# Attention values by seven block products through memory, output projection in units of four heads, low parts on VectorE one unit later

**Profile.** How to read it: one execution, slowest core, us unless ns; L and a number is a source line. 1 busy time by engine, 2 the same in 40 slices (tenths; PEclk the granted TensorE clock), 3 DMA queues, 4 the chain that set the end, 5 groups by cost and what they waited for, 6 DMA issues and landing times.

```text
span 1729.6 us, 33218 instructions
## 1 busy us (share of the span) xinstructions
PE 1619.7 (94%) x11596; PEld 1290.1 (75%) x11596; DVE 1179.9 (68%) x1981; ACT 676.9 (39%) x1316; POOL 920.2 (53%) x679
## 2 busy tenths in 40 slices
PE   4999999986999999999799999998799999999865
PEld 3788887875888888878678888886688888888521
DVE  6766677757666666676677777666776666666576
ACT  4555555542322322223555555553222232322311
POOL 3788888875333234312298888887244333232012
PEclk9999999997999999999999999999899999999998
DMA  2111111122110011102211111112111110110798
GB/s 103 50 49 49 49 49 49 49 84 75 37 49 29 32 49 49 36 13 74 73 49 49 49 49 52 57 49 98 37 49 49 36 49 25 36 49 1 198 233 220
DMA packets 39281, 107.08 MB, mean 62 GB/s; under 512 B 3776, under 2 KB 3904, under 8 KB 39232
## 3 DMA queue, kind: packets, MB, share of 16 engines
q1 hardware_dynamic: 38800, 105.39, 20.5%
q10 hardware_dynamic: 432, 1.05, 0.2%
HBM read 98.04 MB, written 8.39 MB: 62 GB/s over the span
## 4 chain that ended last, share of the span: by engine, by line
PE 83%; DVE 6%; DMA 3%; issue 2%; POOL 2%; SPq 2%; ACT 1%; DVEq 0%; POOLq 0%; ACTq 0%
PE ps L551 34%; PE ps L717 20%; PE ps L686 19%; PE ps L701 6%; DMA xim<-x_scratch 2%; PE ps L572 2%; SPq L359 1%; DVE yacc L1163 1%; POOL acc L448 1%; DVE sc L1021 1%; PE ps L650 1%; DMA raw<-wvo 1%; DVE pt L1153 0%; POOL pt L488 0%; SPq L367 0%
## 5 line engine op out<-in xcount | busy, mean ns | idle before, releaser
L448 POOL TENSOR_TENSOR acc<-acc,sq 128x512 f32<-128x512 f32 x248 | 361.5, 1479 | 78.5 <-ACT sq L819 78.3
L686 PE MATMUL ps<-wv,hTh 128*128 128x512 f32 x1024 | 364.8, 400 | 9.8 <-POOL wv L425 9.8
L897 ACT ACTIVATE oh<-ps,bvp 128x128 fp32r<-128x128 f32 x512 | 159.6, 363 | 507.6 <-PE ps L701 507.5
L422 POOL TENSOR_TENSOR woh<-raw,ones 128x1024 fp32r<-128x1024 f32 x32 | 62.1, 1941 | 512.7 <-PE ps L717 511.0
L1173 DVE SCALAR_TENSOR_TENSOR ol<-ps,cst,oh 128x128 fp32r<-128x128 f32 x512 | 155.9, 346 | 233.3 <-ACT oh L897 232.2
L717 PE MATMUL ps<-woh,oh 128*128 128x512 f32 x512 | 224.8, 439 | 25.3 <-DVE ol L1173 25.3
L686 PEld LDWEIGHTS ps<-wv,hTh 128*128 128x128 f32 x1024 | 195.7, 191 | 55.0 <-POOL wv L425 9.9
L551 PE MATMUL ps<-tTh,wsh 128*128 128x512 f32 x512 | 202.0, 395 | 8.1 <-DVE tTl L1026 5.6
L686 PE MATMUL ps<-wv,hTl 128*128 128x512 f32 x512 | 204.3, 399 | 0.0
L717 PE MATMUL ps<-wol,oh 128*128 128x512 f32 x512 | 203.5, 397 | 0.0
L551 PE MATMUL ps<-tTh,wsl 128*128 128x512 f32 x512 | 201.2, 393 | 0.0
(11 more groups left out here) (130 smaller groups left out, 2842.3 us busy)
## 6 DMA issues: line engine op xcount, KB each, us to landing
raw<-wqk SPq DMA_DIRECT2D x64, 512.0 KB, 3.5
raw<-wvo SPq DMA_DIRECT2D x64, 512.0 KB, 3.5
xim<-x_scratch SPq DMA_DIRECT2D x64, 256.0 KB, 14.8
sc<-x SPq DMA_DIRECT2D x2, 2048.0 KB, 10.1
yacc<-x SPq DMA_DIRECT2D x2, 2048.0 KB, 9.0
xg<-x_scratch SPq DMA_DIRECT2D x16, 256.0 KB, 14.6
out<-zo SPq DMA_DIRECT2D x16, 256.0 KB, 13.7
x_scratch<-yacc SPq DMA_DIRECT2D x1, 2048.0 KB, 7.4
```

Of the source, the lines that this page charges most:

```text
L422: nc.gpsimd.tensor_tensor(hi, raw[s][:, 0:PIECE], ones[:, 0:1].to_broadcast([P, PIECE]), ALU.mult).then_inc(s_cut, 1)
L448: nc.gpsimd.tensor_tensor(a, a, sq[m][:], ALU.add).then_inc(s_acc, 1)
L686: last = mm(ps[:, VB[n % 4], :], a[:, kt, g * P:(g + 1) * P], wv[four % 2][:, b, c], start=kt == 0 and j == 0, stop=kt == KT - 1 and j == 2)
L897: last = fn(oh[u % 2][:, hh, :], ps[:, O0 + u % 2, hh * P:(hh + 1) * P], ACT.Identity, bias=bvp[s][:, hh:hh + 1])
```

**Old kernel.**

| | before |
|---|---|
| time, median of 3 | 1733.5 us |
| the profiled execution | 1731.55 us, span 1729.6 us |
| TensorE matmuls busy | 1619.7 us, 94% of the span |
| VectorE busy | 1179.9 us, 68% |
| ScalarE busy | 676.9 us, 39% |
| GpSimd busy | 920.2 us, 53% |
| granted TensorE clock, mean | 0.976 of full speed |
| moved by DMA | 107.08 MB, 62 GB/s on average |

**Reference program.**

```python
h = conditional_mix(x)                       # (64, 32, 512)
q, k = rms_norm(h @ Wq + bq, gq), rms_norm(h @ Wk + bk, gk)
v = h @ Wv + bv                              # (64, 32, 4096)
a = softmax(einsum("bhqd,bhkd->bhqk", q, k) * 128 ** -0.5)
o = einsum("bhqk,bhkd->bhqd", a, v).reshape(64, 32, 4096)
x = x + o @ Wo + bo
x = x + ffn_int8(conv(x))
```

**Patch.** The value stage stands by itself ahead of the output stage. It takes eight heads at a time and two blocks of 512 rows, and makes their values by the same seven block products as queries and keys, 24 matmuls of 512 columns for each. GpSimd forms the four sums of weight blocks, ScalarE the high and VectorE the low part of each factor; VectorE adds the products up out of PSUM, and the values are stored to a scratch tensor in device memory (1 MB a tile). The output stage loads them back and works in units of four heads and one group: 4 probability-value products and 12 products of the projection. VectorE adds the bias into `ov`, ScalarE rounds it to `oh`, and VectorE forms `ol` in its next unit. GpSimd forms the low part of the output weights once in eight units, ScalarE the high part.

In the stage for queries and keys, scores are made for two heads at once, and one of four sums of squares moves from GpSimd to VectorE. Buffers are laid out anew, the first weights of the second half are loaded after the output stage instead of ahead of its end, and the convolution's first inputs are loaded ahead of the second half's output stage. The core of the diff, added lines only:

```diff
+        def vbank(k, g):
+            return CG * ((k + (k >= VTOT) + 1) % 2) + g
...
+        OLEAD, YLEAD = 2, 3
+        FILL, TURN = 4, 2 * HG
...
+                def octet(c):
+                    sp.dma_start(rawv[c % 2][:].rearrange("p a n -> p (a n)"), wv[c]).then_inc(s_rv[c % 2], 16)
+                def stored(c, j, tile, at):
+                    sp.dma_start(vd[at[0], at[1]], tile[:].rearrange("p g n -> p (g n)")).then_inc(s_vst[j], 16)
...
+                    for j, (idx, tile, at) in enumerate(((3, v22, (2 * c + 1, 1)), (4, vp1, (2 * c, 0)),
+                                                         (5, vu2, (2 * c, 1)), (6, vu3, (2 * c + 1, 0)))):
+                        sp.wait_ge(*vdrained(h, TERMS * c + idx, CG - 1))
+                        stored(c, j, tile, at)
...
+                for j in range(4):
+                    sp.wait_ge(s_vst[j], 16 * OCTS * (h + 1))
+                sp.dma_start(vin[1][:].rearrange("p g n -> p (g n)"), vd[0, 1]).then_inc(s_vin[1], 16)
+                with sp.Fori(1, SETS) as i:
+                    sp.wait_ge(s_wolo, i + h * SETS)
+                    sp.dma_start(wor[:], wo[bass.ds(i, 1)].rearrange("a p n -> p (a n)")).then_inc(s_wr, 16)
                     for s in range(2):
+                        sp.wait_ge(s_pv, HG * i + (h * UNITS - HG + CG * (s + 1)))
+                        sp.dma_start(vin[s][:].rearrange("p g n -> p (g n)"),
+                                     vd[bass.ds(i, 1), s].rearrange("a p n -> p (a n)")).then_inc(s_vin[s], 16)
...
+                        ptt(vs1[:], r[:, 0, :], r[:, 3, :], ALU.add).then_inc(s_vcomb, 1)
+                        ptt(vs2[:], vs1[:], r[:, 1, :], ALU.subtract).then_inc(s_vcomb, 1)
+                        ptt(r[:, 0, :], r[:, 1, :], r[:, 0, :], ALU.subtract).then_inc(s_vcomb, 1)
+                        ptt(vs4[:], r[:, 2, :], vs2[:], ALU.subtract).then_inc(s_vcomb, 1)
...
+                def step(i, k):
+                    if k % HG == 5 and live(i, k + HG):
+                        m = k // HG + 1
+                        pool.wait_ge(s_wohi, 2 * i + (h * SETS + m + 1))
+                        ptt(wol[m % 2][:], wor[:], rnd(woh[m % 2][:]), ALU.subtract).then_inc(s_wolo, 1)
+                run_units(pool, step)
...
+                def vproduct(k):
+                    product = ORDER[k % TERMS]
+                    blk = {P1: b11, P2: b21, P3: b22, P4: t4, P5: t1, P6: t2, P7: t3}[product]
+                    pe.wait_ge(s_vlo, h * VKS + k + 1)
+                    for g in range(CG):
+                        if k == 0 and g == 0:
+                            pe.wait_ge(s_k1, (h + 1) * HEADS)
+                        elif k == 0 and g == CG - 1:
+                            pe.wait_ge(s_sev, (h + 1) * PAIRS - 1)
+                        elif k == 1 and g == CG - 1:
+                            pe.wait_ge(s_sev, (h + 1) * PAIRS)
+                        elif k == VTOT + 1:
+                            pe.wait_ge(s_mean, 3 * h + 1)
+                        elif k == VTOT:
+                            pe.wait_ge(*vdrained(h, k - 1, g))
+                        elif k >= 2:
+                            pe.wait_ge(*vdrained(h, k - 2, g))
+                        for kt in range(KT // 2):
+                            w = slice(kt * VN, (kt + 1) * VN)
+                            for j, (a, b) in enumerate(((0, wsh), (1, wsh), (0, wsl))):
+                                last = mm(ps[:, vbank(k, g), :], blk[a][:, kt, g * P:(g + 1) * P],
+                                          b[k % 2][:, w], start=kt == 0 and j == 0, stop=kt == 1 and j == 2)
+                        last.then_inc(s_vp, 1)
...
                 def step(i, k):
                     if live(i, k):
+                        n = k // CG
+                        if k % CG == 0:
+                            pe.wait_ge(s_vin[n % 2], 32 * i + (h * 16 * SETS + 16 * (n // 2) + 16))
+                            pe.wait_ge(s_pt, CT * i + (h * SOFTS + n + 1))
+                        if k >= 2:
+                            pe.wait_ge(s_o, TURN * i + (h * UNITS + k - 1))
+                        elif isinstance(i, int) and k == 0:
+                            pe.wait_ge(*vdrained(h, VKS - 1, CG - 1))
+                        for hh in range(4):
+                            last = mm(ps[:, OB[k % 2], hh * P:(hh + 1) * P],
+                                      vin[n % 2][:, k % CG, hh * HD:(hh + 1) * HD], pt[n % 2][:, hh, k % CG, :],
                                       start=True, stop=True)
                         last.then_inc(s_pv, 1)
+                    u = k - OLEAD
                     if live(i, u):
+                        m = u // HG
+                        if u % HG == 0:
+                            pe.wait_ge(s_wolo, 2 * i + (h * SETS + m + 1))
+                        pe.wait_ge(s_ol, TURN * i + (h * UNITS + u + 1))
                         if u >= 2:
+                            pe.wait_ge(s_ya, TURN * i + (h * UNITS + u - 1))
+                        for hh in range(4):
+                            w = slice(hh * DM, (hh + 1) * DM)
                             for j, (a, b) in enumerate(((oh, woh), (ol, woh), (oh, wol))):
+                                last = mm(ps[:, YB[u % 2], :], a[u % 2][:, hh, :], b[m % 2][:, w],
+                                          start=hh == 0 and j == 0, stop=hh == 3 and j == 2)
                         last.then_inc(s_y, 1)
                 run_units(pe, step)
...
+                def vhigh(k):
+                    else:
+                        act.wait_ge(s_vp, h * VKS * CG + CG * (k - 1))
+                    fn(wsh[k % 2][:, 0:VW], vsource(k), ACT.Copy).then_inc(s_vhi, 1)
...
+                            act.wait_ge(s_vp, h * VKS * CG + CG * k + g + 1)
+                            fn(vp1[:, g, :], ps[:, vbank(k, g), :], ACT.Copy).then_inc(s_va, 1)
...
                 def step(i, k):
+                    if isinstance(i, int) and i == TURNS and k == TURN - 4 and h + 1 < HALVES:
                         blocks(h + 1)
+                    if live(i, k):
+                        act.wait_ge(s_o, TURN * i + (h * UNITS + k + 1))
+                        if k >= 2:
+                            act.wait_ge(s_y, TURN * i + (h * UNITS + k - 1))
+                        fn(oh[k % 2][:], ov[k % 2][:], ACT.Copy).then_inc(s_oh, 1)
+                    if k % CG == 0 and live(i, k + CG):
+                        exps(i, k // CG + 1)
+                    if k % HG == 4 and live(i, k + HG):
+                        wo_high(i, k // HG + 1)
...
+                def vlow(k):
+                    dve.wait_ge(s_vhi, h * VKS + k + 1)
+                    tt(wsl[k % 2][:, 0:VW], vsource(k), rnd(wsh[k % 2][:, 0:VW]), ALU.subtract).then_inc(s_vlo, 1)
...
+                def post(k, g):
+                    product, bank = ORDER[k % TERMS], ps[:, vbank(k, g), :]
+                    c = k // TERMS
+                    dve.wait_ge(s_vp, h * VKS * CG + CG * k + g + 1)
+                    if product == P6:
+                        dve.wait_ge(s_va, h * OCTS * CG + CG * c + g + 1)
+                        if c and g == 0:
+                            dve.wait_ge(s_vst[2], 16 * (OCTS * h + c))
+                        elif g == 0:
+                            dve.wait_ge(s_acc, (h + 1) * 3 * HEADS)
+                        last = tt(vu2[:, g, :], bank, vp1[:, g, :], ALU.add)
+                    elif product == P7:
+                        dve.wait_ge(*vdrained(h, k - 1, g))
+                        if c and g == 0:
+                            dve.wait_ge(s_vst[3], 16 * (OCTS * h + c))
+                        last = tt(vu3[:, g, :], bank, vu2[:, g, :], ALU.add)
+                    elif product == P5:
+                        dve.wait_ge(*vdrained(h, k - 1, g))
+                        if c and g == 0:
+                            dve.wait_ge(s_vst[0], 16 * (OCTS * h + c))
+                        tt(v22[:, g, :], bank, vu3[:, g, :], ALU.add)
+                        last = tt(vu2[:, g, :], bank, vu2[:, g, :], ALU.add)
+                    elif product == P2:
+                        last = tt(vp1[:, g, :], bank, vp1[:, g, :], ALU.add)
+                    elif product == P3:
+                        dve.wait_ge(*vdrained(h, k - 2, g))
+                        last = tt(vu2[:, g, :], bank, vu2[:, g, :], ALU.add)
+                    else:
+                        last = tt(vu3[:, g, :], bank, vu3[:, g, :], ALU.add)
+                    last.then_inc(s_vb, 1)
...
+                for k in range(VKS):
+                    if k + 1 < VKS:
+                        vlow(k + 1)
+                    if k == 0:
+                        score_out(PAIRS - 1, BANK[P4])
+                    if k % TERMS:
+                        for g in range(CG):
+                            post(k, g)
+                    if k == VTOT - 1:
+                        means()
+                    if k == VTOT:
+                        scales()
```

(193 more changed lines are left out.)

676 lines of the change are left out of this document (334 added, 342 removed).

**Effect.** The edit cost 3.1% of the run time.

The changed kernel takes 1786.05 us, the median of 4 runs (1782.12 to 1789.78), against 1732.15 us before. The ratio is 1.031 with a 95% interval of 1.0283 to 1.0336. The forecast was 1660 us with a range of 1640 to 1690 us.

A forecast was written before the change was run, and what follows sets the result against it. TensorE was taken to bound both changed stages: 391 us of products plus 16 us at starts make 407 us a half for 446, 78 us saved over two halves, 4 us back for stalls. Forecast 1660 us, range 1640 to 1690 us.

The forecast's parts named there:

- the queries and keys, the turn between the halves and the tail stay within some us: Stages outside values and output: forecast to stay within some us, the tail filled by transfers; 4 us taken back for stalls.
- the value stage and a unit of the output: Value and output stages: 672 value products 157 us a half, totals 4, first value product 3; output unit 3.66 us of TensorE.
- GpSimd now works once in eight units there, so little is stretched: Output stage: VectorE, at 13.4 us per four units, stays just below TensorE's 14.6 us, little stretched by GpSimd.
- The forecast's strongest rival: Output stage: contention stretches VectorE's SBUF operations to 1.34 us in all units, 125 us, about 1784 us; slower overall 0.05.
- the forecast's sum: Whole kernel: values and output 407 us a half for 446, other stages nearly unchanged, 4 us back for stalls, 1660 us.
- the 78 us forecast for values and output: Value and output stages: 391 us of products plus 16 at starts, 407 for 446 us a half; saving over two halves.

**Why the prediction was wrong.**

**Main cause: one addition on VectorE, put ahead of a result that the next head waits for.** The kernel became 3.1% slower because the stage for queries and keys takes 38.4 us more in the first half and 42.8 us with the turn in the second, while values and output changed by -16.1 and +2.2 us. With that single addition moved to the end of each head, still on VectorE, the kernel took 1682.6 us in place of 1786.1, 2.8% faster than before the change. With the addition on GpSimd again it took 1686.9 us. With scores put back to where they had been, and the addition left, it still took 1749.6 us, so the new place of the scores made the loss larger but isn't its cause.

**The step that failed: "the queries and keys, the turn between the halves and the tail stay within some us".** The forecast counted engines' work for the new value and output stages and took the rest as unchanged. It did not follow the moved sum of squares into the queries and keys. VectorE was busy 234 us of 336 there, so by busy time there was room for 32 additions of 0.7 us. But the room was not where the addition was put. VectorE and ScalarE hand each head on in a ring: second query part, its square and scaling, the next head's first product, its weights, four reads of PSUM, the next second query part. With the addition the ring takes 11.3 us a head, and TensorE's products 10.3. The idle time of VectorE in the changed kernel lay elsewhere in the ring, at the waits for ScalarE (1.3 us twice a head). Nor was the addition 0.7 us long there: beside an addition of GpSimd that began just ahead of it, it took 1.47 us on average, against 0.68 at the end of the head. By an estimate from the rows, two additions at the undisturbed 0.6 us would have left the ring at 21.0 us a pair of heads against TensorE's 20.5, in place of 22.6. How the loss divides between the place and this lengthening no run shows, since the move to the end of the head ended both.

**How a ring 1 us too long cost 1.5 us a head.** In the changed kernel TensorE waited 2.06 us before the scores of each pair, and in many pairs the products after it stood 0.43 to 0.6 us apart in place of 0.23, with the granted clock at 0.50, its 1.2 GHz level (280.34 to 283.60 us). Where it stayed at 1.00 a pair took 22.6 us (300.47 to 323.11), where it fell after the wait 24.1 (204.30 to 228.40). From 42.3 to 418.5 us the granted clock was 0.95 of full speed and TensorE was busy 344.6 us; with the addition last it was 0.99 and 327.3 us for the same products. Of the 47.5 us between the two (376.2 and 328.7 us for 32 heads), 30 are idle time (31.6 for 1.4 us) and 17 are slower products. So a wait of 2 us was paid again, in the pairs where the clock fell after it, by a part of what followed.

**What was right: the value stage and a unit of the output.** The forecast gave 164 us: 157 for 672 value products, 4 for the totals and 3 for the start. From the first to the last value product 159.4 us pass, totals included. An output unit takes 3.63 us, forecast 3.66. The tail, which was said to stay within some us, was off to the good side: it became 12.4 us shorter, for a reason that no run shows.

**A term that was mis-sized: "GpSimd now works once in eight units there, so little is stretched".** 407 us a half were forecast for values and output, 430.3 and 442.2 came. Once in eight units GpSimd subtracts 2048 columns for 5 us, and VectorE's subtraction for the output tile, 0.68 us, then lasted 4.26 us. Eight units took 31.0 us for 29.0. In eight short pieces the same GpSimd work let VectorE through, and values and output took 414.6 and 428.1 us, 15.7 and 14.1 less. Another part is the start of the output stage: 6.2 us of wait in each half for VectorE's last value additions, and 24.4 us in the second half for the second value tile, loaded behind 20 transfers for the convolution. With that load ahead of them the kernel took 1779.5 us, 6.5 us less.

**The forecast's strongest rival was priced at 1784 us, 2 us from what came, and was still not what happened.** It had contention stretch VectorE's SBUF operations to 1.34 us in every output unit. That length came from one row of the kernel before, which ended 0.55 us after a GpSimd instruction of 1.89 us: it was a wait for that instruction and no length that holds in every unit. The trace of the changed kernel has `ol`'s subtraction at 0.68 us in seven units of eight. The measured time came from another stage, so that the number fits is luck; but the contention itself did show up there, at the one addition that the forecast did not follow.

**What the forecast's sum was worth.** With the addition last and GpSimd's long instruction cut into pieces the kernel took 1654.7 us, 5.3 us below the 1660 forecast. That the total comes so close is luck: of the 78 us forecast for values and output 44.8 came (412.8 and 428.8 us rather than 407 each), and 20.5 us in queries and keys and 10.5 in the tail, which the forecast had at nothing, made up for the rest. Queries and keys are some 10 us a half faster than before, since scores for two heads at once leave 20.5 us a pair in place of 21.1.

**What to carry to other kernels.**

Work that moves to an engine with idle time must be placed in that idle time: follow the ring of hand-overs between engines, sum its durations with the moved instruction in it, at the length that it has beside what the other engines do just then, and compare it with the period of the engine that should bound the stage. A diff that is about one stage has to be read for what it does to the others, down to one instruction in a loop. Where VectorE adds or subtracts two SBUF tensors, keep GpSimd's instructions beside it short, since VectorE waited here for the end of the one that ran.

**What the hardware showed that was not expected.**

GpSimd's two-input operation held up VectorE's operations with two inputs in SBUF that began after it until it ended, and not in proportion: 0.68 us became 4.26 beside a 4.96 us instruction, 4.96 beside one of 4.58, 1.79 beside one of 1.30 (the sums of squares), 1.11 beside pieces of about 0.8 us (6.43 us for eight). Operations of VectorE with one input from PSUM kept their 0.69 us beside it. The Trainium skill says this in "SBUF — State Buffer", section "Who interferes with whom": a VectorE instruction with two SBUF inputs contends with a GpSimd instruction that reads SBUF, the contention is an exclusive lock, and the order of issue decides who blocks. The trace agrees: VectorE's instruction, which began 1.26 us after GpSimd's, ended 0.56 us after it.

GpSimd itself paid for the short pieces, 6.43 us for eight in place of 4.96 for one, and that cost nothing here, since it sat idle for 22.7 us ahead of the eight pieces even so.
